# Two heads at a time through the attention of a transformer block, and other PSUM banks in its feed-forward part

**Profile.** The page is one execution under the profiler, slowest core; times in us unless marked ns, Lnnn a source line. Parts: engine busy times, 40 slices in busy tenths (PEclk is TensorE's granted clock), DMA queues, the critical chain, the costliest instruction groups (busy, mean ns, idle before and its releaser), DMA issues.

```text
span 7240.5 us, 58903 instructions; the slowest of 8 cores (7134.2 to 7240.5 us)
## 1 busy us (share of the span) xinstructions
PE 5360.5 (74%) x20121; PEld 2068.4 (29%) x20519; DVE 1373.9 (19%) x2544; ACT 834.2 (12%) x1075; POOL 621.0 (9%) x1152
## 2 busy tenths in 40 slices
PE   5666766545743888788788888888878888888881
PEld 2222111111111333333333333333333333333330
DVE  3552000000035111111111111111111111111114
ACT  0002322222300110011001000001000100000000
POOL 1011111110000001000110000000010001000000
PEclk7665555555566999999999998789999999999785
DMA  5248999996011444344444443344444444444331
GB/s 89 47 81 190 211 212 213 209 213 146 2 42 32 128 127 119 110 127 124 113 117 127 115 119 110 103 109 126 122 114 117 129 119 113 119 120 114 108 93 66
DMA packets 928043, 868.13 MB, mean 120 GB/s; under 512 B 62976, under 2 KB 786176, under 8 KB 927504
## 3 DMA queue, kind: packets, MB, share of 16 engines
q1 hardware_dynamic: 790448, 528.55, 24.4%
q0 software_dynamic: 137312, 335.79, 22.8%
HBM read 866.32 MB, written 146.80 MB: 140 GB/s over the span
## 4 chain that ended last, share of the span: by engine, by line
PE 55%; DMA 29%; issue 7%; DVE 7%; ACT 2%; DVEq 0%; POOL 0%; another core or an unknown queue 0%; POOLq 0%; ACTq 0%; SPq 0%
PE pS L851 28%; PE px L851 26%; DMA w3s<-w3b 14%; DMA w12b<-wtb 4%; DMA wtb<-w12i 4%; DMA w3b<-wtb 3%; DMA wtb<-w3p 3%; DVE rbuf L851 1%; ACT attTA L851 1%; DVE oac L851 1%; DVE cbuf L851 1%; DVE lnm L851 1%; DMA out<-outb 1%; DMA wstage<-wq 1%; DVE V L851 0%
## 5 line engine op out<-in xcount | busy, mean ns | idle before, releaser
L851 PE MATMUL pS<-uA,w12s 128*128 128x512 bf16 x5517 | 1380.9, 393 | 69.4 <-DVE x1te L851 40.1
L851 PE MATMUL px<-x1te,w12s 128*128 128x512 bf16 x5520 | 1374.8, 391 | 18.1 <-DVE oac L851 11.3
L851 PE MATMUL pS<-w3s,hiddenG 128*128 128x512 bf16 x2759 | 781.5, 406 | 648.1 <-DMA w3s<-w3b 598.2
L851 ACT ACTIVATE s1b<-pS 128x512 bf16<-128x512 f32 x704 | 420.3, 597 | 4260.3 <-PE pS L851 4150.2
L851 DVE TENSOR_TENSOR hiddenG<-s1b,px 128x512 bf16<-128x512 bf16 x704 | 484.0, 688 | 2012.5 <-PE px L851 1969.0
L851 PEld LDWEIGHTS pS<-uA,w12s 128*128 128x128 bf16 x5632 | 562.1, 100 | 777.6 <-issue 246.0
L851 PE MATMUL px<-w3s,hiddenG 128*128 128x512 bf16 x2761 | 779.9, 406 | 3.4 <-issue 0.2
L851 PEld LDWEIGHTS px<-x1te,w12s 128*128 128x128 bf16 x5632 | 562.0, 100 | 724.6 <-issue 190.3
L851 POOL DMA_DIRECT2D w3s<-w3b x704 | 378.7, 538 | 4357.9 <-PE px L851 4236.1
L851 PEld LDWEIGHTS pS<-w3s,hiddenG 128*128 128x128 bf16 x2816 | 245.4, 101 | 1151.9 <-issue 1017.4
L851 PE MATMUL px<-attTA,V 128*65 128x512 bf16 x640 | 288.0, 603 | 289.6 <-DVE ytmp L851 238.1
(11 more groups left out here) (94 smaller groups left out, 1536.4 us busy)
## 6 DMA issues: line engine op xcount, KB each, us to landing
w12s<-w12b SPq DMA_DIRECT2D x704, 512.0 KB, 4.3
w3s<-w3b POOLq DMA_DIRECT2D x704, 256.0 KB, 2.9
wtb<-w12i POOLq DMA_DIRECT2D x234, 384.0 KB, 7.8
w12b<-wtb SPq DMA_DIRECT2D x234, 384.0 KB, 6.3
wtb<-w3p POOLq DMA_DIRECT2D x117, 384.0 KB, 8.0
w3b<-wtb SPq DMA_DIRECT2D x117, 384.0 KB, 6.2
xres<-x SPq DMA_DIRECT2D x16, 512.0 KB, 3.3
out<-outb SPq DMA_DIRECT2D x16, 512.0 KB, 2.6
```

Of the source, the lines that this page charges most:

```text
L851: inst = getattr(engine, meth)(*a, **k)
```

**Old kernel.**

| | before |
|---|---|
| median of 2 runs | 7167.48 us (7145.69 to 7189.27) |
| the profiled execution | 7242.01 us; span of its slowest core (core 4) 7240.5 us |
| spans of the 8 cores in it | 7134.2 to 7240.5 us |
| PE busy | 5360.5 us, 74% of the span |
| DVE / ACT / POOL busy | 19% / 12% / 9% |
| DMA | 868.13 MB, mean 120 GB/s |
| first and last Exp of the attention (start) | 603.0 and 2024.2 us |
| first and last transcode load issued | 12.0 and 1739.7 us |
| shares of the chain that ended last | PE 55%, DMA 29%, issue 7%, DVE 7%, ACT 2% |

**Task.**

```
q_c, q_e = q_lat @ Wq_up_c, q_lat @ Wq_up_e        # rope on q_e, k_e
scores = einsum('bhqd,bhkd->bhqk', q, k) / sqrt(64), causal
y = softmax(scores) @ v                             # 16 heads
x = layernorm(x + y @ Wc)
gating = softmax(top-2 of x @ Wg.T)                 # 8 experts
hidden = silu(x @ W1[e].T) * (x @ W2[e].T)          # 2730 wide, padded to 2816
x = layernorm(x + sum_e gating[e] * (hidden @ W3[e].T))
```

**Patch.** Two heads, 2hp and 2hp+1, now go through the attention together. A step is two key tiles of both heads: the score matmuls alternate between the heads (partitions 0 to 63 and 64 to 127 of KT and QT), each head has two of the four banks of `pS`, its own Exp over 1024 columns and its own buffer. The V matmuls of the step before, two for each head, follow the scores. The end of a query block runs for one head and then for the other. `emit_transcode(7)` stands once in each pass of the loop over head pair and query block, of which there are 32 where there were 64. In the experts, the two banks of hidden tile ht are ht % 4 and 2 + ht % 4 instead of ht % 4 and 4 + ht % 4.

```diff
-    attTA = es_2.enter_context(nc.sbuf_tensor("attTA", [128, 2, 2048], BF16))
-    attTB = attTA
+    attTA = es_2.enter_context(nc.sbuf_tensor("attTA", [128, 2, 1024], BF16))
+    attTB = es_2.enter_context(nc.sbuf_tensor("attTB", [128, 2, 1024], BF16))
...
-    for h in range(NH):
-        hp, hi = h // 2, h % 2
-        off = 64 * hi
+    for hp in range(NH // 2):
         for qS in range(4):
             emit_transcode(7)
             nkc = (qS + 1) * 4
...
+            def y_pair(g2, hi, nkc=nkc):
+                h = 2 * hp + hi
+                attx = attT_bufs[hi]
+                gpar = g2 % 2
+                yb = 4 + hi
+                S.wait("tensor", "ss", m_exp[(g2, hi)])
...
+                for i in range(2):
+                    kc = g2 * 2 + i
+                    my = S.op("tensor", "matmul", pf[yb][0:65, :],
+                              lhsT=V[:, kc, 65 * h:65 * h + 65],
+                              rhs=attx[:, gpar, i * 512:(i + 1) * 512],
...
+            for g2 in range(nkc // 2):
+                for i in range(2):
+                    kc = g2 * 2 + i
                     diag = kc - 4 * qS
...
+                    for hi in range(2):
+                        off = 64 * hi
+                        b = hi * 2 + i
...
+                        S.op("tensor", "matmul", pf[b][:, :],
+                             lhsT=KT[off:off + 64, hp,
+                                     kc * 128:(kc + 1) * 128],
...
+                if g2 > 0:
+                    y_pair(g2 - 1, 0)
+                    y_pair(g2 - 1, 1)
+                gpar = g2 % 2
+                for hi in range(2):
+                    attx = attT_bufs[hi]
...
+                    S.wait("scalar", "sp", m_mm[hi])
+                    mex = S.op("scalar", "activation", attx[:, gpar, 0:1024],
+                               pS[:, hi * 1024:hi * 1024 + 1024], AF.Exp,
+                               bias=cshift[:, 0:1], inc="ss")
...
+            y_pair(nkc // 2 - 1, 0)
+            y_pair(nkc // 2 - 1, 1)
+            for hi in range(2):
+                h = 2 * hp + hi
+                yb = 4 + hi
+                bb = 6 + hi
+                S.wait("scalar", "sp", m_ylast[hi])
+                S.slot_wait("scalar", ("rzs",))
...
-                b1 = ht % 4
-                b2 = 4 + ht % 4
+                b1 = buf
+                b2 = 2 + buf
```

More of the change, by code:

```diff
@@ L421, in build @@
             m_exp = {}
[L422 to L426, removed]
+            m_mm = {}
+            m_ylast = {}
+            def y_pair(g2, hi, nkc=nkc):
[4 more added lines that the diff above has]
+                S.wait("tensor", "ss", m_exp[(g2, hi)])
+                if g2 == 0:
+                    S.bank_wait("tensor", yb)
+                my = None
+                for i in range(2):
[3 more added lines that the diff above has]
+                              rhs=attx[:, gpar, i * 512:(i + 1) * 512],
+                              start=(kc == 0), stop=(kc == nkc - 1),
+                              skip_group_check=True,
+                              inc="sp" if i == 1 else None)
+                S.slot_set(("attT", hi, gpar), "sp", my)
+                m_ylast[hi] = my
@@ L427, in build @@
+            for g2 in range(nkc // 2):
+                for i in range(2):
+                    kc = g2 * 2 + i
                     diag = kc - 4 * qS
-                    S.bank_wait("tensor", i)
                     if i == 0:
-                        S.op("tensor", "matmul", pf[i][:, :],
+                        S.bank_wait("tensor", 0)
+                        S.op("tensor", "matmul", pf[0][:, :],
                              lhsT=ident_bf[:], rhs=umask[:, 0, :],
                              start=True, stop=True)
[L433 to L494, removed]
@@ L495, in build @@
-            S.slot_set(("bsb",), "sv", mtt)
-            S.bank_free(yb, "sv", mtt)
+                    for hi in range(2):
+                        off = 64 * hi
+                        b = hi * 2 + i
+                        if not (i == 0 and hi == 0):
+                            S.bank_wait("tensor", b)
+                        S.op("tensor", "matmul", pf[b][:, :],
+                             lhsT=KT[off:off + 64, hp,
+                                     kc * 128:(kc + 1) * 128],
+                             rhs=QT[off:off + 64, hp,
+                                    qS * 512:(qS + 1) * 512],
+                             start=True, stop=(diag < 0))
+                        if diag >= 0:
+                            S.op("tensor", "matmul", pf[b][:, :],
+                                 lhsT=ident_bf[:], rhs=umask[:, diag, :],
+                                 start=False, stop=True)
+                        last = S.prog["tensor"][-1]
+                        S.cnt["sp"] = S.cnt.get("sp", 0) + 1
+                        m_mm[hi] = S.cnt["sp"]
+                        S.prog["tensor"][-1] = (last[0], last[1], last[2],
+                                                ("sp", 1))
@@ new lines, in build @@
+                if g2 > 0:
[4 more added lines that the diff above has]
+                    attx = attT_bufs[hi]
+                    S.slot_wait("scalar", ("attT", hi, gpar))
+                    if hp == 0 and qS == 0 and g2 == 0 and hi == 0:
+                        S.wait("scalar", "sq", m_consts)
+                    S.wait("scalar", "sp", m_mm[hi])
+                    mex = S.op("scalar", "activation", attx[:, gpar, 0:1024],
+                               pS[:, hi * 1024:hi * 1024 + 1024], AF.Exp,
+                               bias=cshift[:, 0:1], inc="ss")
+                    m_exp[(g2, hi)] = mex
+                    S.bank_free(hi * 2, "ss", mex)
+                    S.bank_free(hi * 2 + 1, "ss", mex)
@@ new lines, in build @@
+            y_pair(nkc // 2 - 1, 0)
[6 more added lines that the diff above has]
+                S.slot_wait("scalar", ("rzs",))
+                S.op("scalar", "activation", rzs[64:65, 0, :],
+                     pf[yb][64:65, :], AF.Ln)
+                S.edge("scalar", "ss")
+                mrz = S.op("scalar", "activation", rzs[64:65, 0, :],
+                           rzs[64:65, 0, :], AF.Exp, scale=-1.0, inc="ss")
+                S.wait("tensor", "ss", mrz)
+                S.bank_wait("tensor", bb)
+                mbb = S.op("tensor", "matmul", pf[bb][0:64, :],
+                           lhsT=ones1[64:65, 0:64], rhs=rzs[64:65, 0, :],
+                           start=True, stop=True, inc="sp")
+                S.slot_set(("rzs",), "sp", mbb)
+                S.wait("vector", "sp", mbb)
+                S.slot_wait("vector", ("bsb",))
+                mbe = S.op("vector", "tensor_copy", bsb[0:64, 0, :],
+                           pf[bb][0:64, :], inc="sv")
+                S.bank_free(bb, "sv", mbe)
+                S.wait("vector", "sv", mbe)
+                if hi == 0:
+                    mtt = S.op("vector", "tensor_mul",
+                               A5[0:64, hp, qS * 512:(qS + 1) * 512],
+                               pf[yb][0:64, :], bsb[0:64, 0, :], inc="sv")
+                else:
+                    S.slot_wait("vector", ("ytmp", qS % 2))
+                    mtt = S.op("vector", "tensor_mul", ytmp[0:64, qS % 2, :],
+                               pf[yb][0:64, :], bsb[0:64, 0, :], inc="sv")
+                    S.wait("sync", "sv", mtt)
+                    m_ydma = S.dma("sync", A5[64:128, hp,
+                                              qS * 512:(qS + 1) * 512],
+                                   ytmp[0:64, qS % 2, :], f"yd{qS % 2}")
+                    S.slot_set(("ytmp", qS % 2), f"yd{qS % 2}", m_ydma)
+                S.slot_set(("bsb",), "sv", mtt)
+                S.bank_free(yb, "sv", mtt)
```

**Effect.** The edit saved 3.6% of the run time.

The changed kernel takes 6972.49 us (median of 11 runs, 6897.09 to 7446.94) against 7191.2 us of the kernel before on the same chips (10 runs). Both medians contain runs in which one die of the chip was held to a lower clock, so every ratio in this document is that of the other runs, and profiles are read, where no other core is named, on core 0, whose die was held back in none of them. The ratio is 0.9643, with a 95% interval of 0.96 to 0.9686: the change makes the kernel faster by 3.6%, about 255 us. The profiled execution took 6907.17 us, with a span of 6905.6 us on its slowest core.

A forecast was written before the change was run, and what follows sets the result against it. The prediction held the attention to be paced by transcoding; 920 us of attention plus about 370 us of leftover jobs against 1430 us, with 10 us for banks, was summed as 130 to 140 us gained: 7035 us, range 6930 to 7125 us.

The forecast's parts named there:

- what bounded the stage: Attention before: paced up to about 1750 us by weight transcoding, DMA share 0.94, not by its own engines.
- the attention's own speed: Old attention left alone: 160 groups at 7.35 us, about 1180 us instead of 1424 us.
- strongest way to the other side: Attention pairs no faster than 7.35 us a group, backlog added to 1180 us: about 7290 us; slower given 0.05.
- the short block: Diagonal query blocks in attention: a pair of two heads takes about 20 us instead of 25.4 us.
- the size of the attention: Paired attention: about 1010 us, possibly 850 us; the sum used 920 us.
- one small term: Paired attention: a granted clock above 0.55 or overlapping scores could bring 1010 us to 850 us.
- low-clock terms: Attention durations: lone diagonal block 12.7 us; paired blocks about 20 instead of 25.4 us, further groups about 8 instead of 9.3.
- the reason given for the clock: TensorE nearly gapless in long query blocks of the paired attention, so the granted clock could exceed 0.55.
- the floor of 830 us: Transcoding during attention: 28 jobs per head pair take 104 us, so attention lasts at least 830 us.
- the 99 jobs: Transcode jobs left behind the attention, 353 - 30 - 224, at 3.7 us each: 366 us with TensorE idle.
- fast end: Attention stage at its shortest: 830 plus 370 us against 1430 us before, 230 us sooner.
- 10 us for the banks: The other banks in the experts give some 10 us.

**Why the prediction was right on the direction and low on the size.**

The forecast was 7035 us, 1.8% faster, in a range of 6930 to 7125 us. The median of 6972.49 us lies in the range, but five of the eleven runs, 6897.09 to 6917.74 us, lie below its lower end, and the ratio gives 3.6%, twice the forecast gain. That the median fell inside is luck: it is the one value between those five and five runs above 7190 us.

**Main cause.** Before, the attention was held to the pace of the weight transcoding: SyncE issues in order, and on average 14 transcode stores stood between two of the small DMAs that the attention needs (7 within an odd head, 35 across an even one), at a DMA share of 0.93. TensorE waited 249.5 us directly for them on core 0. The change halves the jobs for each head pair and query block, from 14 to 7, and at the same time makes the attention fast enough to be done early: 794 us from first to last Exp instead of 1435 us. What is left of the transcoding then runs alone and ends 67 us later than before, but the attention's last 276 us (2032.2 - 1755.8), in which the DMA engines had nothing to do, are gone. On core 0, from the last store to the first Wc matmul it was 303.6 us before and is 13.7 us now; 289.9 less 67.3 is the 223 us at the first Wc matmul. Both halves are needed: the sparse jobs with heads one by one cost 1.6% (ratio 1.016), and the paired attention with the dense jobs, 14 between any two small DMAs, gained 1.7% (ratio 0.9831, TensorE waiting 519.9 us for the small DMA), where both gain 3.6%.

**Right: what bounded the stage, and the attention's own speed.** The forecast read 1180 us for the unpaced old attention from 31 Exp in 228 us. With sparser jobs and nothing else changed it took 1194.6 us. Its strongest way to the other side, about 7290 us if pairs ran no faster, is what the same run measured: 7263.91 us. (The forecast gave the attention before 1424 us from first to last Exp; its own table has 603.0 to 2024.2 us, 1421 us.)

**Right: the short block.** A pair of diagonal query blocks was forecast at about 20 us at the low clock; the first one of the changed kernel, from its filler matmul at 603.93 us to the next at 624.06 us, took 20.1 us at a granted clock of 0.58.

**Failed: the size of the attention.** The sum took 920 us, from 1010 us at the low clock and 850 us if the clock rose or scores overlapped. It took 794 us. The two were written as alternatives of one small term, and both came, and went together. The scores of two heads overlap: four in 1.04 us, where four of one head take 1.88 us and two 1.03 us at the same granted clock of 0.50. With V matmuls put between them, so that in steps without masks they cannot overlap, the attention took 928.5 us at a granted clock of 0.60, against 794.0 us at 0.75. So pairing without the overlap brought 1194.6 down to 928.5 us, and the overlap with the clock that came along the other 134 us; how these divide between overlap and clock is not shown. The low-clock terms were also a little long: by them, 25.4 us for two lone diagonal blocks and 9.3 us for a further group of both heads, the attention before would take 32 x 25.4 + 48 x 9.3 = 1259 us, where 1194.6 us were measured. The Trainium skill, page "TensorE: Matmul & The Clock Gate", section "Part 3: Packing small matmuls — row/col tiling", states that matmuls with a small contraction in different row groups of the array run at the same time; the trace agrees, with 1.04 us for four instead of 1.88.

**Failed: the reason given for the clock.** The forecast expected a higher clock because TensorE would be nearly gapless. The clock did rise, from 0.54 to 0.75, but being gapless does not account for it: with the V matmuls between the scores TensorE was busy for 87% of the attention at a granted clock of 0.60, and for 27.65 us of one stretch of 29 us at 0.50, while the changed kernel had it busy for 81% at 0.75. In the one-by-one attention 640 useless matmuls over the whole array raised it from 0.55 to 0.85 and shortened the attention by 229 us. In these runs the clock was higher where scores overlapped and where the useless matmuls were added, but a cause is not shown, since no run held everything else still. The Trainium skill, same page, section "Part 1: The HAM clock gate", says that "the default state is throttled, and activity releases the throttle"; those 29 us differ, with TensorE busy for 27.65 us and the clock still at 0.50, and the measurement decides.

**Failed: the floor of 830 us and the 99 jobs.** The forecast let the attention take at least 830 us, as 28 jobs for each head pair at 3.7 us. That counts jobs that need not go out in that time: 41 loads had been issued by 603 us, 11 more than the forecast's 30, and the last 12 of the attention's 224 had not gone out when it ended, so only 201 did in its 801 us. So the attention could be shorter than the floor, and 111 jobs (353 - 41 - 201), not 99, were left behind it. TensorE's gap came out at 425.8 us, not 366 us. The forecast had the two parts as independent terms. In fact a faster attention leaves more jobs behind, and the stage's end stands where the transcoding ends: 353 - 41 = 312 loads from 603 to 1815.6 us, 3.9 us each. That total, 1213 us, is close to the forecast's fast end of 830 + 370 = 1200 us, and the gain of 223 us to its 230 us. The middle of that range, not the fast end, was put in the sum, and the sum itself was not added up right: 1430 - 920 - 370 is 140 us, and with 10 us for the banks 150, not 130 to 140. How little the attention's own speed then counts shows in the order with V matmuls between the scores: its attention was 134 us slower, and its first Wc matmul 75 us later.

**Open: 10 us for the banks.** The changed kernel with the old banks gave 0.9636 against 0.9643, and 4620 against 4616 us for the experts on the mean of eight cores. Over all profiles but that of before, the mean of cores 0 to 3 is 4623 us with the old banks (three kernels) and 4614 us with the new (four kernels, 4608 to 4623 us). A term of 10 us is neither confirmed nor refuted.

**What to carry to other kernels.**

Where a background stream and a compute stage share an in-order queue, find which of the two holds the other and count the items between two hand-overs: here, on average, 14 jobs of 3.8 us between two small DMAs (299 loads from 603 to 1746 us) set the pace of a stage that could go faster. Thinning the stream and speeding up the stage are worth little or cost time one without the other, so they are to be costed together, as the later of two ends and not as a sum. Matmuls with 64 rows of contraction are best issued side by side with others that use the other half of the rows (1.04 us for four, not 1.88), and the granted clock belongs in the estimate at both of its levels.

**What was not expected of the hardware.**

- With 640 useless matmuls added, the one-by-one attention with sparse jobs made the kernel faster (ratio 0.9832 against 1.016 without them; shortest runs 7014.98 and 7246.81 us): TensorE's busy time in the attention fell from 885.58 to 783.14 us as the granted clock rose from 0.55 to 0.85.
- The granted clock stayed at 0.50, the lower level of 1.2 GHz, through 29 us in which TensorE was busy for 27.65 us, with V matmuls put between the scores of the two heads, so that scores of 64 rows ran without a partner beside V matmuls of 65 columns and one filler matmul a step.
- Two scores of one head, then two of the other (rows 0 to 63 twice, then 64 to 127 twice) took 1.04 us together at a granted clock of 0.50, as with strict alternation. Why the order costs nothing was not taken apart.
